# Four maximum items of two attention steps placed one by one between the score matmuls

### What does this kernel compute?

```python
x = x + attn(layernorm(x))        # below
x = x + ffn(layernorm(x))         # 128 x 128 ternary weights, rounded activations

# attn, for each of 16 heads:
logits = q @ k.T / 8              # 2048 x 2048, causal
attn = softmax(logits)            # needs the maximum of each row
out = attn @ v
# then all heads side by side @ Wo + bo
```

### Which lines change?

In an odd step the second of the two items moves behind the unit's scores. In an even step the scores are split at the head, and the first item stands between head A and head B. The matmuls themselves, the waits that each one has, and the orders of the other engines stay.

```diff
--- before.py
+++ after.py
@@ -585,24 +585,25 @@
                           kx[pair.parity][h][:, BLOCK * ch:BLOCK * ch + w], start=True, stop=True
                           ).then_inc(max_made, 1)
 
-            def scores(pair, u):
+            def scores(pair, u, heads=(A, B)):
 
                 b, j = UNIT[u]
-                if j == 0:
-                    wait(pe, drained["k"], pair.count(BLOCKS, b + 1))
-                    wait(pe, qy_in[b % 2], pair.count(2 * QY_DMAS, (b // 2 + 1) * QY_DMAS))
-                of, v = unit_before(pair, u, 2)
-                wait(pe, probs_done, pair.count(UNITS, u - 1))
+                if heads[0] == A:
+                    if j == 0:
+                        wait(pe, drained["k"], pair.count(BLOCKS, b + 1))
+                        wait(pe, qy_in[b % 2], pair.count(2 * QY_DMAS, (b // 2 + 1) * QY_DMAS))
+                    wait(pe, probs_done, pair.count(UNITS, u - 1))
                 c0 = min(first_column(b, j), BLOCK - SMALLEST_N)
                 keys = slice(P * j, P * (j + 1))
-                for h in (A, B):
+                for h in heads:
                     to = st_ps[u % 2][:, h, :]
                     pe.matmul(to[:, c0:BLOCK], kx[pair.parity][h][:, keys],
                               qx[pair.parity][h][:, BLOCK * b + c0:BLOCK * (b + 1)],
                               start=True, stop=False, skip_group_check=True)
                     mm = pe.matmul(to[:, c0:BLOCK], ky[pair.parity][h][:, keys], qy[b % 2][h][:, c0:BLOCK],
                                    start=False, stop=True, skip_group_check=True)
-                mm.then_inc(scores_done, 1)
+                if heads[-1] == B:
+                    mm.then_inc(scores_done, 1)
 
             def values(pair, u):
 
@@ -663,14 +664,22 @@
 
             def step(pair, s):
                 now, u = at_step(pair, s)
-                found = items_at(pair, s)
+                items = items_at(pair, s)
                 if u % 2:
-                    for of, k in found:
+                    for of, k in items[:1]:
                         item(of, k)
-                if now.exists:
-                    scores(now, u)
-                if not u % 2:
-                    for of, k in found:
+                    if now.exists:
+                        scores(now, u)
+                    for of, k in items[1:]:
+                        item(of, k)
+                else:
+                    if now.exists:
+                        scores(now, u, (A,))
+                    for of, k in items[:1]:
+                        item(of, k)
+                    if now.exists:
+                        scores(now, u, (B,))
+                    for of, k in items[1:]:
                         item(of, k)
                     for ago in (2, 1):
                         of, v = unit_before(now, u, ago)
```

### Where does the old version spend its time?

One profiled execution on the slowest core, in us unless ns is written; L12 is line 12 of the kernel. 1 busy time (PEld: TensorE's weight loads), 2 busy tenths in 40 slices (PEclk: granted clock), 3 DMA queues, 4 the chain that ended last, 5 costly groups with the idle time before them and its releaser, 6 DMA issues.

```text
span 975.4 us, 15744 instructions
## 1 busy us (share of the span) xinstructions
PE 876.2 (90%) x3929; PEld 504.2 (52%) x3929; DVE 793.6 (81%) x1849; ACT 417.0 (43%) x605; POOL 521.5 (53%) x588
## 2 busy tenths in 40 slices
PE   4787999999998999999998999999999999998883
PEld 2443554555564554555654455555655554554542
DVE  7557889879877698888877698888887898869885
ACT  2532543345543444445543444344543444433551
POOL 6534454664456454664447453774447554763570
PEclk9979999999999999999999999999999999998995
DMA  3100121111000111111101111010101111000000
GB/s 89 33 22 2 36 45 44 24 30 33 12 6 21 36 44 44 23 30 23 23 1 24 36 36 53 12 41 23 23 1 23 25 45 44 18 16 1 22 1 22
DMA packets 27928, 26.48 MB, mean 27 GB/s; under 512 B 11200, under 2 KB 19136, under 8 KB 27328
## 3 DMA queue, kind: packets, MB, share of 16 engines
q1 hardware_dynamic: 27840, 25.46, 10.5%
HBM read 3.28 MB, written 1.05 MB: 4 GB/s over the span
## 4 chain that ended last, share of the span: by engine, by line
PE 63%; DVE 14%; issue 9%; POOL 5%; ACT 3%; DVEq 0%; POOLq 0%; ACTq 0%
PE o_ps L621 20%; PE max L584 11%; PE st L600 9%; PE st L603 9%; PE misc L557 3%; DVE part_max L835 3%; POOL acc L1113 2%; PE misc L536 2%; PE misc L504 2%; POOL acc L1109 1%; ACT probs L725 1%; DVE o_norm L826 1%; DVE acc L868 1%; PE misc L517 1%; POOL probs L1088 1%
## 5 line engine op out<-in xcount | busy, mean ns | idle before, releaser
L1113 POOL TENSOR_TENSOR acc<-acc,probs 128x512 f32<-128x512 f32 (+5 forms) x256 | 344.5, 1346 | 242.9 <-ACT probs L725 223.0
L725 ACT ACTIVATE probs<-st 128x1024 f32<-128x1024 f32 (+1 forms) x320 | 280.5, 896 | 357.7 <-PE st L603 342.3
L835 DVE TENSOR_REDUCE part_max<-max 128x1 f32<-128x512 f32 x384 | 254.3, 682 | 50.3 <-PE max L584 47.3
L621 PE MATMUL o_ps<-probs,v 128*64 128x512 f32 (+3 forms) x1280 | 277.5, 549 | 8.2 <-POOL probs L1088 7.0
L868 DVE TENSOR_TENSOR acc<-acc,probs 128x512 f32<-128x512 f32 (+1 forms) x192 | 156.6, 816 | 2.6 <-ACT probs L725 0.7
L621 PEld LDWEIGHTS o_ps<-probs,v 128*64 128x64 f32 x1280 | 75.1, 137 | 139.8 <-issue 90.6
L1109 POOL TENSOR_TENSOR acc<-probs 128x512 f32<-128x512 f32 (+2 forms) x32 | 54.0, 1688 | 95.4 <-ACT probs L725 95.4
L840 DVE TENSOR_REDUCE part_max<-max 128x1 f32<-128x256 f32 (+1 forms) x188 | 76.6, 408 | 11.9 <-PE max L584 11.7
L1087 POOL TENSOR_TENSOR columns<-columns 128x1 f32<-128x1 f32 x128 | 42.4, 331 | 71.0 <-ACT probs L725 68.9
L843 DVE CUSTOM_DVE_ANT_0 junk<-max,mask_qk 128x128 f32<-128x128 f32 x252 | 71.0, 282 | 3.8 <-issue 3.0
L600 PE MATMUL st<-qx_0a,kx_0a 128*128 128x512 f32 (+2 forms) x160 | 63.5, 397 | 7.1 <-issue 5.7
(11 more groups left out here) (161 smaller groups left out, 1401.1 us busy)
## 6 DMA issues: line engine op xcount, KB each, us to landing
v<-xn SPq DMA_DIRECT2D x4, 1024.0 KB, 4.6
kx_0a<-kx_0a SPq DMA_DIRECT2D x16, 128.0 KB, 2.2
kx_0b<-kx_0b SPq DMA_DIRECT2D x16, 128.0 KB, 2.3
kx_1a<-kx_1a SPq DMA_DIRECT2D x16, 128.0 KB, 2.3
kx_1b<-kx_1b SPq DMA_DIRECT2D x16, 128.0 KB, 2.3
x_sb<-in_L_attn_x SPq DMA_DIRECT2D x4, 256.0 KB, 3.5
qy_0a<-qx_0a SPq DMA_DIRECT2D x8, 128.0 KB, 2.2
qy_0b<-qx_0b SPq DMA_DIRECT2D x8, 128.0 KB, 2.3
```

The source lines that it names most:

```text
L621: mm = pe.matmul(o_ps[HEAD * h:HEAD * (h + 1), c0:BLOCK], v_sb[pair.parity][:, j, HEAD * h:HEAD * (h + 1)], probs[u % RING][:, h, c0:BLOCK ...
L725: act.activation(probs[u % RING][:, :, c0:BLOCK], st_ps[u % 2][:, :, c0:BLOCK], ACT.Exp, scale=SCALE).then_inc(probs_done, 1)
L835: dve.tensor_reduce(part_max[:, b, row, ch:ch + 1], logits[:, :], AX.X, ALU.max).then_inc(max_taken, 1)
L1113: pool.tensor_tensor(to[:, :, c0:BLOCK], to[:, :, c0:BLOCK], probs[u % RING][:, heads, c0:BLOCK], ALU.add).then_inc(acc_pool, 1)
```

### How long did it take before?

| | |
|---|---|
| median of 3 runs | 978.1 us (977.81 to 980.51) |
| the profiled execution | 977.08 us, span 975.4 us |
| TensorE busy (PE) | 876.2 us, 90% |
| VectorE busy (DVE) | 793.6 us, 81% |
| ScalarE busy (ACT) | 417.0 us, 43% |
| GpSimd busy (POOL) | 521.5 us, 53% |
| stretch from 400 to 520 us | PE 115.55 us, DVE 101.26 us busy |
| chain that ended last | PE 63%, DVE 14%, issue 9% |

### Did it help?

Run time went up by 1.4%.

The changed kernel takes 992.1 us, median of 4 runs (989.64 to 995.9), against 979.1 us for the kernel before on the same chip: a ratio of 1.0136, with a 95% interval of 1.0096 to 1.0175. It is slower by 13 us; 974 us was forecast.

A forecast was written before the change was run, and what follows sets the result against it. TensorE was taken to set the pace at 4.70 us per round of two steps, VectorE following at about 4.4 us. Some 4 of 29 us idle were expected back: 978 - 4 = 974 us, range 964 to 984.

The forecast's parts named there:

- exponentials of odd units 0.2 us earlier: On ScalarE, exponentials of odd units start 0.2 us earlier and those of even ones later, with room for both.
- VectorE idling for the second item: In each round VectorE now idles some 0.45 us waiting for the second item, and is partly later at the fourth.
- The gain of 4 us from the second item's wait: On TensorE, stalls at the second item go unless VectorE hands them to the fourth; some 4 us come back.
- the 29 us of idle time of TensorE ahead of items: TensorE's matmul idle, 29 us, taken as a pair's second item waiting for the bank of the second item before.
- The strongest way to the other side: VectorE, later at the fourth item, stalls TensorE 0.05 us in each of 160 rounds: 8 us, 986 us; slower had 0.23.

### Why was the prediction wrong?

**The main cause, which the prediction did not have at all.** Once in each pair of heads, in step 7, VectorE copies the next pair's weights (0.39 us) close to the moment at which GpSimd begins an addition of 2.36 us. Behind the copy VectorE has a subtraction and a normalisation to do, and the order of the two engines decides how often this string is held. In the kernel before, the copy was first by 0.30 us, and only the subtraction was held, for 2.79 us. In the changed kernel the copy is second by 0.09 us and takes 2.56 us; then the normalisation meets GpSimd's next addition and takes 2.85 us, and the whole string takes 6.28 us in place of 3.82. TensorE then waits 2.40 us for VectorE, where it waited 0.24 us, and goes on at half its clock for some microseconds. A single wait that makes GpSimd's addition come behind the copy, with all four items left spread, brought 992.1 us to 976.17 us (ratio to the kernel before 1.0004, interval 0.9972 to 1.0035). And the kernel before, with no item moved, rose to 993.01 us when a spare reduction of 0.5 us made the copy late, while the same reduction behind the copy left it at 977.66 us.

The Trainium skill, "SBUF — State Buffer", section "Who interferes with whom", says that VectorE's two-port modes (which copies and casts can enter) contend with GpSimd, and its instructions with two SBUF inputs with GpSimd instructions that read SBUF; that the one that issues first has the shared ports for its whole instruction, and that issue order decides who is blocked. This case's traces agree: the same copy took 0.39 us when it began first and 2.56 us when it began 0.09 us late. Which order a given schedule has, the rule alone doesn't tell.

**How the order came to be swapped.** "The orders of the other engines stay" is true of each engine's own list, and that was the trap: the order between two engines was fixed by no wait. Moving the second item behind the odd unit's scores did two things at once. The scores were done one item earlier, so the exponential, and the addition that waits for it, began earlier: counted from the first item of step 7, 2.72 us where it was 2.89 us. And VectorE had the second item later, so its copy began at 2.81 us where it was 2.59 us. A margin of 0.30 us can't stand a shift of 0.39 us. The prediction even named both shifts (exponentials of odd units 0.2 us earlier, VectorE idling for the second item), and found room for each on its own engine; what VectorE and GpSimd do to each other stood at nothing in its sum, without a reason. That is the step that failed. With only the second item of odd steps moved, the kernel took 987.23 us and had the swap and most of the loss; with only the scores of even steps split, it took 977.63 us and had neither the swap nor a loss that can be told from zero.

**How the loss adds up.** Four of the pairs are hit in the traced execution; from the first item of step 7 to that of step 9 each is 2.6 to 2.7 us longer, 10.6 us in all. TensorE's wait for the first item of step 9 is 2.40, 2.40, 2.40 and 2.34 us there, where it was 0.24, 0.24, 0.24 and 0.88 us. The following round adds 0.62, 1.38, 0.96 and 1.95 us, 4.9 us in all. In each of the four a stretch at a granted clock of 0.50 (the lower level, 1.2 GHz) stands at that place, and the two rounds that lose most have the longer ones; in the kernel before, the clock at these four places was 1.00 throughout. 10.6 + 4.9 = 15.5 us of the 16.4 us by which the span of the traced execution grew (991.8 - 975.4). In two further pairs the copy was swapped too, but there the normalisation was the one that had met GpSimd before (2.83 us) and was now free of it (0.68 us): 2.39 + 0.43 + 0.68 = 3.50 us against 0.25 + 0.42 + 2.83 = 3.50 us, so the swap cost nothing.

**The gain of 4 us from the second item's wait.** The prediction took the 29 us of idle time of TensorE ahead of items for waits at the second item, and expected 4 us of them back when that item moves. The term is zero, because hardly any of that time stands there. Sorted by the item that they stand ahead of, the 33 waits of the kernel before are 12 ahead of the first item of an odd step (11.0 us), 8 ahead of the first item of an even step (8.0 us) and 13 before the loop begins (10.1 us). Not one stands ahead of a second item; idle moments of 0.15 us or less, which are not in these 33, come to 1.0 us there.

A smaller delay does follow the first item of an odd step: in the kernel before, the second item started over 0.1 us late in 92 of 145 rounds, 17.6 us in sum (worked out from the starts of the matmuls, beyond the 0.23 us by which matmuls of 512 columns otherwise follow each other, and less for fewer columns). But in the changed kernel, where a score matmul stands in that place, the delay is there in the same 92 rounds, 14.6 us in sum, as here, where the score starts 0.34 us behind the item and the next score 0.23 us behind that:

```profile
422.72 0.50 PE L584 MATMUL max<-kx_1a,qx_1a 128*128 128x512 f32 x1
423.06 0.39 PE L600 MATMUL st<-qx_1a,kx_1a 128*128 128x512 f32 x1
423.29 0.40 PE L603 MATMUL st<-qy_1a,ky_1a 128*128 128x512 f32 x1
```

So most of it was no wait of the second item for its bank either; what makes it stays open. And no gain is seen in the times: with GpSimd made to wait for the copy, the kernel with the spread items took 976.17 us, and the one with the old order 973.99 us; the ratios to the kernel before, run beside each, are 1.0004 and 0.998, and their intervals overlap.

**The strongest way to the other side** that the prediction named, 986 us by 0.05 us of lateness in each of 160 rounds, had the direction and not the mechanism. The round shown in the result took 4.72 us against 4.70, and all rounds but those of steps 7 and 9 are 1.4 us longer together. VectorE's idle time ahead of its reductions of items grew by 11.8 us, where 0.45 us in each of 160 rounds would be 72 us, and 7.7 us of that remained with the wait on GpSimd, when the loss was gone.

### What carries over to other kernels?

Before matmuls are moved by a few tenths of a microsecond, look in the timelines for places where VectorE and GpSimd begin SBUF work at nearly the same time, and read which is first and by how much. Then count how often VectorE's string of work is held in either order: here once with the copy first and twice with it second in four pairs, and once in both orders in two others, where the swap was free. Where such a margin is smaller than the shift, fix the order with a wait: here neither the wait nor, with it, the spread items cost anything that can be told from zero. And when a change that touches every round moves the time, compare the traces round by round first: here nearly all of the loss sat in two rounds of twenty.

### What was not expected of the hardware?

A copy that began 0.09 us behind GpSimd's addition was held for all of it: 2.56 us, where it takes 0.38 us undisturbed. The instructions behind it then met GpSimd's next work and took 0.91 and 2.85 us, where they take 0.69 and 0.68 us undisturbed, so that a swap of 0.39 us in relative timing cost VectorE 2.46 us against an order in which one of the three was held. The wait of 2.40 us that this put on TensorE was followed by a stretch at a granted clock of 0.50 (read over the 4.00 us behind it), so that the stall was paid for a second time.
